# Graph-attention and top-k FFN kernel: the twice-applied argmax of the first two graphs through one-hot matmuls, VectorE's and ScalarE's order in the head changed, one block for both paths

## What was changed

- Graphs 0 and 1 look "twice" up on the chip: one-hots of the argmax's low 7 bits are transposed on TensorE (8 matmuls), copied to SBUF by ScalarE, and multiplied with the argmax's two 7-bit parts (8 matmuls); VectorE picks by the upper bits. Graphs 2 and 3 keep the way through DRAM.
- VectorE's order: the row list of graph 0 comes ahead of most leads of graph 1; five of its eight leads stay in the head, three move into step 0 of graph 0. The low parts of W1 are made between the chunks of layer 0. The constants of the ending move from the head to step 4.
- Graph 1's row list moves by one step (to steps 1 to 3), and the chunks of layer 0 for the third group of rows move from steps 4 to 6 to steps 5 to 7. The loads and leads of graph 2 shift by one step.
- The ten sums of squares of the weights move from VectorE to ScalarE (steps 3 to 7 of graph 0, two a step).
- Both paths stand in one block: the flag has a semaphore of its own, semaphores are cleared in the complete path only, and GpSimd waits for the last scatter at the very end, after it has read the flag.
- The bias row uses the memory of `exp0` in place of that of `diag`.

```diff
@@ -122,13 +122,13 @@
         e.iota(k.slot_i, [[1, P]], base=0, channel_multiplier=0).then_inc(pool_made, 1)
-        e.iota(k.row_i[:], [[P, NT]], base=0, channel_multiplier=1).then_inc(pool_made, 1)
+        e.iota(k.row_i, [[P, NT]], base=0, channel_multiplier=1).then_inc(pool_made, 1)
     k.pool = pool
         e.tensor_copy(k.slot[:], k.slot_i).then_inc(dve_made, 1)
-        e.tensor_copy(k.row[:], k.row_i[:]).then_inc(dve_made, 1)
+        e.tensor_copy(k.row[:], k.row_i).then_inc(dve_made, 1)
         e.wait_ge(dve_made, 2)
@@ -510,8 +510,11 @@
                                  in_=rows[:, b], in_offset=None).then_inc(scattered, 16)
+    f.pool = pool
+    def over(e):
         e.wait_ge(scattered, B * 16)
-    f.pool = pool
+    f.over = over
@@ -782,11 +785,13 @@
     BASE_AT = {3: (0, 1), 4: (2, 3), 5: (4, 5), 6: (6, 7)}
-    LEADS_AT = {(0, 0): (2, 0), (0, 1): (2, 2), (0, 2): (2, 4), (0, 3): (2, 6),
+    LEADS_AT = {(0, 1): (2, 0), (0, 2): (2, 2), (0, 3): (2, 4), (0, 4): (2, 6),
                 (0, 5): (3, 0), (0, 6): (3, 2), (0, 7): (3, 4), (1, 0): (3, 6)}
-    LOADS_AT = {(0, 0): (2, 0, 4), (0, 1): (2, 4, 2), (0, 2): (2, 6, 2), (0, 3): (3, 0, 2), (0, 4): (3, 2, 2),
+    LOADS_AT = {(0, 0): (2, 0, 4), (0, 2): (2, 4, 2), (0, 3): (2, 6, 2), (0, 4): (3, 0, 2), (0, 5): (3, 2, 2),
                 (0, 6): (3, 4, 2), (0, 7): (3, 6, 2)}
     ARGMAX_AT = {(0, 4): 2, (1, 1): 3}
+    HEAD_LEADS = 5
+    BY_DMA = 2
     RANKS_AT = {5: range(0, 3), 6: range(3, 6), 7: range(6, NT)}
@@ -851,6 +856,10 @@
         row_parts = small("row_parts", [P, 2, NT], BF16)
+        ident = small("ident16", [P, P], BF16)
+        whose = s.diag[:].rearrange("p t c -> p (t c)").bitcast(BF16)[:, 0:N]
+        whose_ps = ps[:, 5:7].rearrange("p a b -> p (a b)")
+        twice_ps = ps[:, 7, 320:320 + 2 * NT * NT].rearrange("p (t a u) -> p t a u", a=2, u=NT)
         with ExitStack() as layers:
@@ -875,7 +884,7 @@
         w0_raw, w1_raw = y, s.x1
-        b1_raw = s.diag[:].rearrange("p t c -> p (t c)")
+        b1_raw = exp0[:].rearrange("p a b -> p (a b)")
         count_ps, place_ps, list_ps = ps[:, 7, 16:16 + NT], ps[:, 7, 32:33 + NT], ps[:, 7, 48:48 + 2 * CT]
...
@@ -988,8 +1001,8 @@
             for kk in range(KD):
-                if kk == KD // 2 and between:
-                    between(e)
+                if between:
+                    between(e, kk)
                 for i, (w, x) in enumerate(PARTS):
@@ -1041,19 +1054,19 @@
             e.wait_ge(xa_read, b * NT + NT)
-            if b:
-                e.wait_ge(index_in, b * (NT * 16))
+            if b > BY_DMA:
+                e.wait_ge(index_in, (b - BY_DMA) * (NT * 16))
             v.inc(e.tensor_copy(argmax[:], top_at[:, :, 0]))
         def pe_argmax(e, b):
-            e.wait_ge(argmax_made, b + 1)
+            e.wait_ge(argmax_made, b - BY_DMA + 1)
             e.matmul(argmax_ps, argmax_f[:], k.ident[:], start=True, stop=True).then_inc(argmax_turned, 1)
         def dve_argmax_rows(e, b):
-            e.wait_ge(argmax_turned, b + 1)
-            if b:
-                e.wait_ge(argmax_out, b * 16)
+            e.wait_ge(argmax_turned, b - BY_DMA + 1)
+            if b > BY_DMA:
+                e.wait_ge(argmax_out, (b - BY_DMA) * 16)
             e.wait_ge(v.sem, v.value())
@@ -1072,14 +1085,13 @@
         def sp_argmax(e, b):
-            e.wait_ge(argmax_ready, b + 1)
+            e.wait_ge(argmax_ready, b - BY_DMA + 1)
             e.dma_start(argmax_dram[b].rearrange("(t p) o -> t (p o)", p=P), argmax_rows).then_inc(argmax_out, 16)
-            e.wait_ge(argmax_out, (b + 1) * 16)
-            if b:
-                e.wait_ge(slot_in, b * (NT * 16))
+            e.wait_ge(argmax_out, (b - BY_DMA + 1) * 16)
+            e.wait_ge(slot_in, b * (NT * 16))
             for t in range(NT):
@@ -1102,10 +1114,49 @@
-            e.wait_ge(index_in, (b + 1) * (NT * 16))
-            split_7(e, twice[:], parts[:])
+            if b >= BY_DMA:
+                e.wait_ge(index_in, (b - BY_DMA + 1) * (NT * 16))
+                split_7(e, twice[:], parts[:])
             e.tensor_tensor(marks[:], slots(P), columns(parts[:, 0], P), ALU.is_equal).then_inc(pairs_made, 1)
             e.tensor_tensor(upper[:], slots(NT), columns(parts[:, 1], NT), ALU.is_equal).then_inc(pairs_made, 1)
+        def dve_whose(e, b):
+            e.wait_ge(xa_read, b * NT + NT)
+            split_7(e, top_at[:, :, 0], parts[:])
+            e.tensor_tensor(marks[:], slots(P), columns(parts[:, 0], P), ALU.is_equal).then_inc(whose_made, 1)
+            v.inc(e.tensor_tensor(upper[:], slots(NT), columns(parts[:, 1], NT), ALU.is_equal))
+        def pe_whose(e, b):
+            e.wait_ge(whose_made, b + 1)
+            for t in range(NT):
+                ins = e.matmul(whose_ps[:, t * P:(t + 1) * P], marks[:, t], ident[:], start=True, stop=True)
+            ins.then_inc(whose_turned, 1)
+        def act_whose(e, b):
+            e.wait_ge(whose_turned, b + 1)
+            e.activation(whose, whose_ps, ACT.Copy).then_inc(whose_copied, 1)
+        def pe_lookup(e, b):
+            e.wait_ge(whose_copied, b + 1)
+            for t in range(NT):
+                ins = e.matmul(ps[:, 7, 320 + t * 2 * NT:320 + (t + 1) * 2 * NT], whose[:, t * P:(t + 1) * P],
+                               parts[:].rearrange("p a t -> p (a t)"), start=True, stop=True)
+            ins.then_inc(looked_up, 1)
+        def dve_twice(e, b):
+            e.wait_ge(looked_up, b + 1)
+            found = marks[:, 0].rearrange("p (t a u) -> p t a u", a=2, u=NT)
+            e.wait_ge(v.sem, v.value())
+            done(e.tensor_tensor(found, twice_ps, upper[:].unsqueeze(2).to_broadcast([P, NT, 2, NT]), ALU.mult))
+            both = bits[:].bitcast(F32)
+            done(e.tensor_reduce(both.rearrange("p a t -> p t a"), found, AX.X, ALU.add))
+            v.inc(e.tensor_copy(parts[:], both))
+            if b:
+                e.wait_ge(slot_in, b * (NT * 16))
+            done(e.scalar_tensor_tensor(out=twice[:], in0=both[:, 1], scalar=float(P), in1=both[:, 0],
+                                        op0=ALU.mult, op1=ALU.add))
@@ -1189,14 +1240,15 @@
-        def dve_bound_weights(e, i):
+        def act_bound_weights(e, i):
             col = Q_W0 + i if i < KI else Q_W1 + i - KI
-            done(e.tensor_tensor_reduce(out=junk, in0=part, in1=part, scale=1.0, scalar=0.0, op0=ALU.mult,
-                                        op1=ALU.add, accum_out=bounds[:, col:col + 1]))
+            if i:
+                e.wait_ge(weights_squared, i)
+            e.activation(junk, part, ACT.Square, accum_out=bounds[:, col:col + 1]).then_inc(weights_squared, 1)
@@ -1207,6 +1259,7 @@
             e.wait_ge(att_in, 64)
+            e.wait_ge(weights_squared, KI + H)
             dve_bound_rest(e)
@@ -1258,7 +1311,7 @@
             done(e.tensor_tensor(e1, e1, e0, ALU.mult))
-            e.tensor_scalar(flag[:], e1, -1.0, 1.0, ALU.mult, ALU.add).then_inc(bound_made, 1)
+            e.tensor_scalar(flag[:], e1, -1.0, 1.0, ALU.mult, ALU.add).then_inc(verdict, 1)
@@ -1272,14 +1325,14 @@
             g = b * NQ + 1 + S // GS
+            if g == 2:
+                return g, ((), (0, 1, 2), (3, 4, 5), (6, 7))[S % GS]
             return (g, ((0, 1, 2), (3, 4, 5), (6, 7), ())[S % GS]) if g < B * NQ else (g, ())
-        layers_block = ctx.enter_context(ExitStack())
-        block = layers_block.enter_context(nc.Block())
-        @block.sync
-        def _(e):
+        lead = Names()
+        def sync(e):
             def w1_chunk(c):
@@ -1299,14 +1352,13 @@
                 sp_lead(e, 1, t)
-            sp_argmax(e, 0)
             for c in range(2, KD):
                 w1_chunk(c)
+            sp_lead(e, 1, 4)
+            sp_places(e, 0)
+            for t in range(5, NT):
+                sp_lead(e, 1, t)
             s.sp_consts(e)
-            for t in range(4, NT):
-                sp_lead(e, 1, t)
-            sp_places(e, 0)
-            sp_argmax(e, 1)
@@ -1320,9 +1372,9 @@
                         sp_square(e, b * SLOTS + S)
+                    if S == 2 + (not b) and b + 1 < B:
+                        sp_places(e, b + 1)
                     if S == 2:
-                        if b + 1 < B:
-                            sp_places(e, b + 1)
                         if b == 0:
...
@@ -1373,9 +1424,7 @@
             k.pool(e)
-            pool_twice(e, 0)
             pool_rows(e, 0)
-            pool_twice(e, 1)
             for b in range(B):
...
@@ -1419,42 +1468,34 @@
                 dve_lead(e, 0, t)
-            dve_argmax(e, 0)
+            dve_whose(e, 0)
             for c in range(KI):
                 if c == 0:
-                    dve_argmax_rows(e, 0)
-            e.wait_ge(b1_in, 32)
-            e.tensor_scalar(b1_raw, b1_raw, 1.0, None, ALU.add).then_inc(b1_more, 1)
-            for t in range(4):
-                dve_lead(e, 1, t)
+                    e.wait_ge(b1_in, 32)
```

(193 more changed lines are left out.)

## The computation

```python
def gat_layer(x, adj, W, a_self, a_neigh, b):
    feat = jnp.einsum('nf,hfo->hno', x, W)
    e = leaky_relu(attn_self[:, :, None] + attn_neigh[:, None, :], 0.2)
    e = e + MASK_VAL * (1.0 - adj)[None, :, :]          # MASK_VAL = -1e10
    alpha = jax.nn.softmax(e, axis=-1)
    out = jnp.einsum('hnm,hmo->hno', alpha, feat) + b[:, None, :]
    out = jnp.transpose(out, (1, 0, 2)).reshape(out.shape[1], -1)
    return jax.nn.elu(out)

def per_graph(x, a):                                    # 4 graphs of 1024 nodes
    h = gat_layer(x, a, W0, a_self0, a_neigh0, b0)      # 256 -> 8 heads of 128
    return gat_layer(h, a, W1, a_self1, a_neigh1, b1)   # 1024 -> 8 heads of 128

def ffn(x, Wr, br, W1, b1, W2, b2):                     # x: (4, 1024, 1024)
    logits = (x @ Wr + br)[..., 0]
    weights, idx = jax.lax.top_k(logits, k)             # k = 128 of 1024 tokens
    # tokens: idx in rising order; rw: softmax of their weights
    h = jax.nn.gelu(fx @ W1 + b1, approximate=False)    # fx: the chosen rows; 4096 hidden
    return x.at[bidx, tokens].add(rw[..., None] * (h @ W2 + b2))

x = x + per_graph(ctx_512, _layernorm(x))               # the "adjacency" is layernorm(x)
x = x + ffn(_layernorm(x), ...)
```

## Where the time went without the edit

| | before |
|---|---|
| time, median of 3 runs | 839.01 us (835.39 to 840.48) |
| the profiled execution | 840.29 us, its span 838.6 us |
| PE busy | 671.0 us (80%) |
| DVE busy | 548.5 us (65%) |
| ACT busy | 336.5 us (40%) |
| POOL busy | 161.0 us (19%) |
| chain that ended last | PE 52%, DVE 22%, DMA 11%, issue 5%, ACT 4%, POOL 3% |

### Its profile

How to read it: one execution, slowest core, us unless ns; L and a number is a source line. 1 busy time by engine, 2 the same in 40 slices (tenths; PEclk the granted TensorE clock), 3 DMA queues, 4 the chain that set the end, 5 groups by cost and what they waited for, 6 DMA issues and landing times.

```text
span 838.6 us, 9574 instructions
## 1 busy us (share of the span) xinstructions
PE 671.0 (80%) x3280; PEld 557.0 (66%) x3280; DVE 548.5 (65%) x1091; ACT 336.5 (40%) x566; POOL 161.0 (19%) x139
## 2 busy tenths in 40 slices
PE   0005878968997699969477999998989999999991
PEld 0004667746876578847476878786868888888991
DVE  9877797979876887788238968354453435254771
ACT  4535454544653264335241725170412414050750
POOL 0326131464606600711320000200000000001000
PEclk9999898979899799989697999999999999999996
DMA  8933067476279637999994665640421414142830
GB/s 253 315 134 113 10 232 287 163 158 157 100 262 272 156 126 269 249 239 373 358 237 132 185 220 178 206 140 26 124 78 51 151 50 150 35 143 101 253 122 29
DMA packets 94087, 143.37 MB, mean 171 GB/s; under 512 B 7634, under 2 KB 67154, under 8 KB 94036
## 3 DMA queue, kind: packets, MB, share of 16 engines
q1 hardware_dynamic: 84308, 115.44, 41.6%
q0 software_dynamic: 9728, 27.30, 14.2%
HBM read 115.42 MB, written 27.30 MB: 170 GB/s over the span
## 4 chain that ended last, share of the span: by engine, by line
PE 52%; DVE 22%; DMA 11%; issue 5%; ACT 4%; POOL 3%; SPq 0%; ACTq 0%; DVEq 0%; POOLq 0%
PE ps L741 20%; PE ps L723 19%; PE ps L994 8%; PE ps L945 3%; DMA fw<-in_L_ffn_W_dram 3%; DVE bn L245 3%; DVE ps L247 2%; DMA layer_rows<-y 2%; DVE diag L321 2%; POOL x L233 1%; DVE top_at L1033 1%; DVE top L1032 1%; DVE hT_lo L975 1%; DMA fx<-layer_rows,token 1%; DMA cx<-in_ctx_dram,ctx_list 1%
## 5 line engine op out<-in xcount | busy, mean ns | idle before, releaser
L741 PE MATMUL ps<-fxT_hi,fw_hi 128*128 128x512 f32 (+2 forms) x352 | 121.9, 346 | 2.5 <-DVE fxT_lo L567 2.5
L741 PE MATMUL ps<-fxT_hi,fw_lo 128*128 128x512 f32 (+2 forms) x352 | 121.6, 345 | 0.0
L741 PE MATMUL ps<-fxT_lo,fw_hi 128*128 128x512 f32 (+2 forms) x352 | 121.5, 345 | 0.0
L723 PE MATMUL ps<-fw_hi,hid_hi 128*128 128x512 f32 x256 | 106.3, 415 | 16.2 <-DVE fx L646 9.1
L994 PE MATMUL ps<-w_hi,hT_hi 128*128 128x512 f32 x256 | 106.7, 417 | 0.0
L723 PE MATMUL ps<-fw_hi,hid_lo 128*128 128x512 f32 x256 | 104.3, 407 | 0.0
L723 PE MATMUL ps<-fw_lo,hid_hi 128*128 128x512 f32 x256 | 104.2, 407 | 0.0
L994 PE MATMUL ps<-w_lo,hT_hi 128*128 128x512 f32 x256 | 103.0, 402 | 0.0
L994 PE MATMUL ps<-w_hi,hT_lo 128*128 128x512 f32 x256 | 102.8, 402 | 0.0
L687 ACT ACTIVATE fw_hi<-fw 128x1024 fp32r<-128x1024 f32 x44 | 46.1, 1049 | 133.6 <-PE ps L723 133.6
L576 DVE TENSOR_TENSOR fw_lo<-fw,fw_hi 128x1024 fp32r<-128x1024 f32 x44 | 52.9, 1222 | 59.0 <-ACT fw_hi L667 58.9
(11 more groups left out here) (225 smaller groups left out, 1301.7 us busy)
## 6 DMA issues: line engine op xcount, KB each, us to landing
fw<-in_L_ffn_W_dram SPq DMA_DIRECT2D x88, 512.0 KB, 4.7
xa<-in_x_dram SPq DMA_DIRECT2D x32, 512.0 KB, 5.3
x<-in_x_dram SPq DMA_DIRECT2D x8, 2048.0 KB, 11.1
out_dram<-x SPq DMA_DIRECT2D x32, 512.0 KB, 5.7
layer_rows<-y SPq DMA_DIRECT2D x16, 512.0 KB, 4.8
x<-in_L_xattn_W_dram SPq DMA_DIRECT2D x8, 512.0 KB, 7.4
cs<-in_ctx_dram SPq DMA_DIRECT2D x16, 256.0 KB, 3.2
y<-in_L_xattn_W_dram SPq DMA_DIRECT2D x2, 512.0 KB, 8.4
```

What stands on the lines that cost most here:

```text
L723: ins = e.matmul(ps[:, 2 + r % 2], hids[w][:, j, b * P:(b + 1) * P], w2s[x][:, j, h * HALF:(h + 1) * HALF], start=(j == 0 and n == 0), sto ...
L741: ins = e.matmul(ps[:, j % 2, at], w1s[w][:, j % 2, kk], fxT[x][:, kk, at], start=(kk == 0 and i == 0), stop=(kk == KD - 1 and i == 2))
```

## Measured

The edit hardly moved the run time (+0.31%).

| | before | after |
|---|---|---|
| time, median | 838.81 us (17 runs, 835.39 to 840.93) | 841.16 us (17 runs, 838.44 to 842.47) |
| profiled execution's span | 838.6 us | 838.9 us |
| PE busy | 671.0 us | 680.2 us |
| DVE busy | 548.5 us | 539.2 us |
| ACT busy | 336.5 us | 349.4 us |

The ratio after to before is 1.0031, with a 95% interval of 1.0017 to 1.0045: hardly a change, and a small one to the slower side. The two profiled executions lie closer together (840.29 and 840.61 us), so the traces show only 0.3 us of the 2.35 us between the medians.

A forecast was written before the change was run, and what follows sets the result against it. The prediction took VectorE and a round trip through DRAM to bound the head, and TensorE to carry the later graphs and FFN. 839 less 15 us kept from the head and 3 us at the end gave 821 us, range 811 to 832.

The forecast's parts named there:

- The head: Before layer 0: on-chip lookup and less VectorE work start layer 0 about 20 us earlier, layer 1 some 16 us earlier.
- I keep 15 us: Graph 0's steps: VectorE's added and removed work about even, so 15 us of the earlier start is kept.
- TensorE's wait for VectorE: Step 0 of graph 0: the step is overfull and TensorE waits some 4 us, mostly regained in later steps.
- ScalarE has room for the squares: Graph 0's steps: ScalarE can take the ten sums of squares, 1.13 us each on VectorE; no loss was counted.
- The rest shifts with it: Later graphs and the FFN: they move by the same 15 us, since TensorE carries them.
- The end: After the last scatter's issue: 14 us for landing, block ends, clearing and flag; one block saves about 3 us.
- The slower case that was named: Graph 0: step 0's three leads and ScalarE's squares delay layer-0 chunks beyond the head's saving, 850 us; slower by over 1%: 0.05.

## Review

### Why the prediction was wrong

The prediction said 821 us, 811 to 832; the time is 841.16 us, against 838.81 before. The main cause of the measured outcome: the head gained 17.5 us, and the steps of graph 0 behind it lost 23.6 us, most of it in three places where something was put ahead of what the next engine waits for: a 4 MB load of x ahead of a tile (8.2 us with that alone mended), sums of squares on ScalarE ahead of the activations that TensorE waits for (6.5 us), and loads of tiles ahead of context rows (2.9 us). Mended together, the three took the kernel from 841.2 to 824.7 us (with the squares of the weights left out), and to 826.4 us with the squares computed on VectorE.

- **The head: right.** It was said that the lookup on the chip and the smaller amount of work on VectorE bring the first step of layer 1 forward by some 16 us. Its exponential on ScalarE starts at 79.81 us in place of 97.29 us, 17.5 us earlier. Layer 0 starts at 52.02 us, with 52 us forecast, and its interleaved low parts give back 3.2 us, with 3 to 5 us forecast. How much of this the lookup and how much the smaller amount of work gave was not tried singly.
- **"I keep 15 us" through graph 0's steps: this step failed.** It was said that VectorE's added and removed work are about even, that some 4 us are lost in step 0 and mostly regained, and so that 15 us are kept. None was kept: by the first step of graph 1 the changed kernel is 6.1 us behind. The sums of work were compared, and not what each engine and queue has ahead of the work that is waited for. (The ten sums of squares taken off VectorE were put at 1.13 us each; in the trace before they start 1.3 us apart.)
- **The load queue was not looked at.** The change moved the loads and leads of graph 2 to one step later and left the 4 MB load of x where it was; so the tile for step 4 is issued at 110.58 us behind the 4 MB issued at 108.96 us, and VectorE idles for it until 126.98 us, 11.1 us, with the low part of the next context rows behind it in its program. With only the 4 MB moved behind the tile the kernel took 833.0 us, 8.2 us less.
- **TensorE's wait for VectorE was put at 4 us in step 0, mostly regained; it is 7.8 us, between steps 1 and 2, and is not regained.** From step 0 to step 1 nothing is lost (11.4 us after, 11.7 us before), but from step 1 to step 2 it takes 16.0 us in place of 7.1. TensorE waits there for VectorE's row list of graph 1. Part of that is a second effect of the load queue. In step 0 SyncE's loads of graph 2's tiles wait for ScalarE's squares of graph 1's last tiles, which ScalarE now makes in step 1. The 256 KB of context rows behind them in the queue are late, and ScalarE waits 5.6 us. With these rows loaded first the kernel took 838.3 us, 2.9 us less, and TensorE's wait fell to 4.4 us. The rest of the wait stayed at 4.4 us in every run with this order; what it comes from stays open (below).
- **"ScalarE has room for the squares": wrong.** ScalarE is busy only 42% of the span. But each pair of squares takes about 2.2 us in front of the relu and exponential that free TensorE's next bank, and more than half of it comes out in the time. Without the squares the kernel took 834.7 us, 6.5 us less; with both load orders mended, they cost 7.5 us on ScalarE and 1.7 us, within the noise, on VectorE. The move off the fuller engine was itself a loss.
- **The rest shifts with it: right.** From the first step of graph 1 to the last of graph 3 the lag stays between 4.7 and 6.5 us, but for one step of graph 3 with 3.3 us. By the last scatter it is 4.4 us (827.81 us against 823.42 us).
- **The end: right in size.** 3 us were said for one block, out of 14 us from the last scatter's issue on; it was 15.2 us. From the issue of the last scatter to the end of the span it is now 11.1 us, 4.1 us less. How much of that is the block, the clearing or the read of the flag was not tried singly.
- **The sum.** 17.5 - 23.6 + 1.7 (regained between graph 1 and the last scatter) + 4.1 = -0.3 us, which is the difference of the two profiled spans, 838.6 and 838.9 us. The medians differ by 2.35 us; the other 2 us are in no trace.
- **The slower case that was named.** It held three leads in step 0 and ScalarE's squares to be what could eat the gain. It is borne out in part: graph 0's steps did lose more than the head saved (23.6 against 17.5 us), though the time came to 841 us and not 850, and the squares cost 6.5 us of it. The leads are not cleared. With the squares back on VectorE (steps 2 to 7) and both load orders mended, VectorE was busy 12.5 us more and the kernel 14.8 us faster than the changed one; but that adds no work to steps 0 and 1, where the leads stand.
- **What stays open.** Of the 23.6 us, the three mended together give back 16.5 us of the time. In that run the first step of graph 1 is 10.6 us earlier than in the kernel before (167.22 us against 177.81 us), where step 0 of graph 0 is 18.0 us earlier, so 7.4 us are still lost. Of these, 5.1 us are lost between steps 1 and 2. There VectorE is busy 26.5 of the 28 us from 75 to 103 us, with the three moved leads and the lookup, and TensorE waits 4.4 us for the row list of graph 1, which stands behind three leads of graph 2 in VectorE's program. Whether the amount of this work or only its order costs the time was not tried. The waits of TensorE for the gathered context rows (3.9 us), for the row list of graph 2 (4.3 us) and for ScalarE (5.2 us) were not tried either.

### What to carry to other kernels

When a change moves loads and their uses by a step, list the in-order load queue anew and look at what large transfer now stands ahead of each load: here the one that did not move cost 8 us, and a load held up by the wait of the loads before it cost some 3 us. Ask of work moved to an engine that is 40% busy not whether it has room but what stands behind the new instruction in its program; if that frees a bank that TensorE waits for, much of the duration is paid: here 6.5 to 7.5 us for some 11 us of squares. And read a gain at several landmarks along the run, not at the end alone: here a table of one event per step shows that 17.5 us were won and 23.6 lost.

### What the runs showed of the hardware

Two 512 KB loads issued 1.6 us behind 4 MB in the same queue took 16.4 and 17.2 us to landing, and 5.9 and 6.1 us when they were issued ahead of it; the median of all such loads is 4.7 us. A sum of squares over 128 x 1,024 on ScalarE takes 1.02 us and a further instruction of 0.19 us that reads the sum; two of them hold up what follows by 2.2 us.

After its wait of 7.8 us, between steps 1 and 2, TensorE ran at half of its speed for the rest of the step. The timeline of TensorE after, ahead of the wait and behind it, and the stretch from 98.0 to 107.2 us (stretch, length; busy of PE, PEld, DVE, ACT, POOL with counts; granted clock; DMA share; GB/s):

```profile
95.59 0.39 PE L1007 MATMUL ps<-w_lo,hT_hi 128*128 128x512 f32 x1
95.82 0.39 PE L1007 MATMUL ps<-w_hi,hT_lo 128*128 128x512 f32 x1
...
105.22 0.63 PE L1007 MATMUL ps<-w_hi,hT_lo 128*128 128x512 f32 x1
105.65 0.63 PE L1007 MATMUL ps<-w_hi,hT_hi 128*128 128x512 f32 x1
```

```profile
98.00:107.20 9.20, 3.24 (x16) 2.67 (x17) 7.78 (x20) 4.48 (x13) 0.00 (x0) 0.53 0.44 142
```

The matmuls start 0.23 us apart ahead of the wait, where the granted clock is 1.00 (91.2 to 98.0 us), and 0.43 us apart behind it, with a granted clock of 0.53, close to the lower level (1.2 GHz). The Trainium skill, page "TensorE: Matmul & The Clock Gate", section "Wait — 56ns, not 53.3ns?", gives 215.7 ns and 426.7 ns for 512 columns at the two levels; at the lower level the starts here agree, at the upper one they are 0.230 us apart, some 7% more than the page has. The matmuls behind the wait thus took 0.2 us more each up to the end of the step, so this wait cost TensorE somewhat more than its own length.
